# Halves of four batches side by side: three groups per expert stage, and the window attention split in two

### What does this kernel compute?

```python
t = _to_tokens(x)                                    # [8, 1024, 128]
t = t + _L2_attn_ref(_ln_t(t), ...)
t = t + _L2_ffn_ref(_ln_t(t), ...)                   # gelu experts
t = t + _L3_attn_ref(_ln_t(t), ...)                  # windows of 32, shifted by 16
t = t + _L3_ffn_ref(_ln_t(t), ...)                   # silu experts
...
# _L2_ffn_ref
logits = xt @ Wr + br
top_p, top_idx = jax.lax.top_k(jax.nn.softmax(logits, axis=-1), 2)
weights = top_p / top_p.sum(axis=-1, keepdims=True)
xe = xn[None] * ln_g[:, None] + ln_b[:, None]
h = gelu(einsum('end,edh->enh', xe, W1) + b1)        # H = 512
y = einsum('enh,ehd->end', h, W2) + b2
# _L3_ffn_ref
h = silu(einsum('nc,ehc->neh', flat, w1)) * einsum('nc,ehc->neh', flat, w3)   # H = 341
out = einsum('ne,nec->nc', gates, einsum('neh,ech->nec', h, w2))
```

### What does the change do?

Both expert stages get three groups: 16, 16 and 32 tiles in the gelu stage (23, 23 and 39 units), 32, 20 and 12 in the silu stage (39, 27 and 19 units), 85 units each. Routing is done in two halves of four batches. In the gelu stage the first group is sent while the second half is still being routed. The window attention on batches 0 to 3 runs at the end of the gelu stage, while the last 32 tiles are fetched and added. Then comes the silu routing of batches 0 to 3 with the weight setup, then the window attention on batches 4 to 7 with the silu stage's first group sent beside it (from the fourth pair of tiles on, eight pairs each wait for a step of the attention), then the silu routing of batches 4 to 7. ScalarE takes half of the normalising or all of it, straight into the rows that are sent, where GpSimd copied them before; VectorE makes the low parts of the gelu weights, which GpSimd made. The probabilities are written over the logits. The tables of the attention (masks, turned weights) are made in the gelu routing block. The diff, cut to its core:

```diff
-GROUP_TILES = [8, 16, 24, 16]
-GROUPS = len(GROUP_TILES)
-GROUP_UNITS = [(2 * n * P + E * (UNIT - 1)) // UNIT for n in GROUP_TILES]
...
+class Plan:
+    def __init__(self, tiles, parts):
+        self.tiles, self.parts, self.groups = tiles, parts, len(tiles)
+        self.units = [(2 * n * P + E * (UNIT - 1)) // UNIT for n in tiles]
+        self.first_tile, self.first_unit = ([sum(n[:g]) for g in range(self.groups + 1)] for n in (tiles, self.units))
+        self.all_units = self.first_unit[-1]
+        self.group_of = [g for g, n in enumerate(self.units) for _ in range(n)]
+        assert all(n % SEND == 0 for n in tiles)
+        assert [(self.first_tile[a], self.first_tile[b]) for a, b in parts] == [(0, PT), (PT, TT)]
+    def of_groups(self, scratch):
+        return [scratch[n][self.units[:g].count(n)] for g, n in enumerate(self.units)]
+GELU_PLAN = Plan([16, 16, 32], [(0, 2), (2, 3)])
+SILU_PLAN = Plan([32, 20, 12], [(0, 1), (1, 3)])
...
+    def turn_batch(self, pe, b):
+        pe.wait_ge(self.by_scalar, b + 1)
+        part = b // PB
+        if self.share[part]:
+            pe.wait_ge(self.by_vector, sum(PB for p in range(part) if self.share[p]) + b % PB + 1)
+        if b >= 2:
+            pe.wait_ge(self.uT_ready, b - 1)
+        for j in range(NT):
+            done = pe.transpose(self.turn[b % 2][j // 4][:, P * (j % 4):P * (j % 4) + P],
+                                self.normed[:, b * NT + j, :], self.ident[:, :])
+        done.then_inc(self.turn_ready, 1)
...
+def send_group(pool, plan, g, normed, places, sorted_rows, sent, pace={}):
+    for at in range(plan.first_tile[g], plan.first_tile[g + 1]):
+        if at % 2 == 0 and (at - plan.first_tile[g]) // 2 in pace:
+            pool.wait_ge(*pace[(at - plan.first_tile[g]) // 2])
+        for r in range(2):
+            pool.indirect_dma_start(
+                out=sorted_rows[g], out_offset=bass.IndirectOffsetOnAxis(ap=places[:, at, r:r + 1], axis=0),
+                in_=normed[:, at, :], in_offset=None).then_inc(sent[g], 16)
+        if at % 2 == 1:
+            pool.wait_ge(sent[g], (at + 1 - plan.first_tile[g]) * 2 * 16)
...
-        for start, tiles in ((52, range(FIRST_TILE[2])), (FIRST_UNIT[3] + self.TO_DOWN + 6, range(*FIRST_TILE[2:4]))):
-            for i, n in enumerate(tiles):
+        for start, g in self.adds:
+            for i, n in enumerate(range(self.plan.first_tile[g], self.plan.first_tile[g + 1])):
...
+            def _(pool):
+                route.constants_of(pool)
+                tables.gpsimd(pool)
+                pool.wait_ge(route.placed, 1)
+                send_group(pool, plan, 0, normed, places, group_rows, sent)
...
+            def _(pe):
+                pe.wait_ge(setup.loaded[3], 32)
+                route.turn_batch(pe, 0)
+                for b in range(PB):
+                    if b + 1 < PB:
+                        route.turn_batch(pe, b + 1)
+                    route.score_batch(pe, b)
+                route.turn_batch(pe, PB)
+                route.turn_batch(pe, PB + 1)
+                route.score_batch(pe, PB)
+                route.count_part(pe, 0)
+                route.turn_batch(pe, PB + 2)
+                route.score_batch(pe, PB + 1)
+                route.turn_batch(pe, PB + 3)
+                pe.wait_ge(route.placed, 1)
+                setup.tensor(pe, route.totals, route.ahead)
+                tables.tensor(pe, route.totals)
+                route.score_batch(pe, PB + 2)
+                route.score_batch(pe, PB + 3)
+                route.count_part(pe, 1)
...
+            def _(dve):
+                steps = Steps(dve, route.steps_sem)
+                route.norm.take_stats(dve, tokens, 0)
+                route.norm.finish(dve, steps, 0)
+                for b in range(PB):
+                    route.normalise_by_vector(dve, b)
+                route.norm.take_stats(dve, tokens, 1)
+                for b in range(PB):
+                    route.take_scores(dve, b)
+                route.norm.finish(dve, steps, 1)
+                dve.wait_ge(setup.loaded[3], 32)
+                route.place(dve, steps, 0)
+                for b in range(PB, PB + 2):
+                    route.take_scores(dve, b)
+                setup.vector(dve)
+                for b in range(PB + 2, B):
+                    route.take_scores(dve, b)
+                route.place(dve, steps, 1)
...
+        units = Units(t, kind, plan, sent, w_up, w_down, up_bias, down_bias, ident, tokens, normed, gates, places,
+                      owners, group_rows, group_results, "gx_", banks, ((46, 0), (60, 1)))
+        window = WindowAttention(t, "w1_", tables, tokens, 0, PB, banks, normed[:, :, :])
...
+            units.add_until(dve, TT)
...
+                def _(pe):
+                    setup.turn_router(pe, route.totals)
+                    setup.tensor(pe, 0, route.totals, route.ahead)
+                    route.turn_batch(pe, 0)
+                    for b in range(PB):
+                        if b + 1 < PB:
+                            route.turn_batch(pe, b + 1)
+                        route.score_batch(pe, b)
+                    setup.tensor(pe, 1, route.totals, route.ahead)
+                    route.count_part(pe, 0)
+                    pe.wait_ge(route.placed, 1)
+                    setup.tensor(pe, 2, route.totals, route.ahead)
...
+                def _(dve):
+                    steps = Steps(dve, route.steps_sem)
+                    route.steps = steps
+                    route.norm.take_stats(dve, tokens, 0)
+                    route.norm.finish(dve, steps, 0)
+                    for b in range(PB):
+                        route.normalise_by_vector(dve, b)
+                    for b in range(PB):
+                        route.take_scores(dve, b)
+                    route.place(dve, steps, 0)
...
+                window = WindowAttention(Tools(nc, second), "w2_", tables, tokens, PB, B, banks, normed[:, PT:TT, :])
+                block = second.enter_context(nc.Block())
+                @block.gpsimd
+                def _(pool):
+                    send_group(pool, plan, 0, normed, places, group_rows, sent,
+                               {3 + i: (window.mixed_ready, i + 1) for i in range(2 * PB)})
...
+                def _(pe):
+                    window.tensor(pe, ())
+                    route.turn_batch(pe, PB)
+                    for b in range(PB, B):
+                        if b + 1 < B:
+                            route.turn_batch(pe, b + 1)
+                        route.score_batch(pe, b)
+                    route.count_part(pe, 1)
...
+                def _(dve):
+                    window.vector(dve)
+                    steps = route.steps
+                    route.norm.take_stats(dve, tokens, 1)
+                    route.norm.finish(dve, steps, 1)
+                    for b in range(PB, B):
+                        route.normalise_by_vector(dve, b)
+                    for b in range(PB, B):
+                        route.take_scores(dve, b)
+                    route.place(dve, steps, 1)
...
+                      group_rows, group_results, "sx_", banks, ((49, 0), (77, 1)))
...
-            units.send(pool)
+            for g in range(1, plan.groups):
+                send_group(pool, plan, g, normed, places, group_rows, sent)
...
```

More of the change, by code:

```diff
@@ L177, in _ @@
             fills = 0
-            for rows in sorted_rows:
+            for rows in [x for several in sorted_rows.values() for x in several]:
                 for at in range(0, rows.shape[0], 8 * P):
@@ L932 @@
 SEND = 4
-GROUP_TILES = [8, 16, 24, 16]
-GROUPS = len(GROUP_TILES)
-GROUP_UNITS = [(2 * n * P + E * (UNIT - 1)) // UNIT for n in GROUP_TILES]
-FIRST_TILE, FIRST_UNIT = ([sum(n[:g]) for g in range(GROUPS + 1)] for n in (GROUP_TILES, GROUP_UNITS))
-NU = FIRST_UNIT[-1]
-assert sum(GROUP_TILES) == TT and NU % 4 == 0 and all(n % SEND == 0 for n in GROUP_TILES)
 BIG = 3.0e38
 ROUND = 1.5 * 2.0 ** 23
+PB = B // 2
+PT = TT // 2
+class Plan:
[11 more added lines that the diff above has]
+SILU_PLAN = Plan([32, 20, 12], [(0, 1), (1, 3)])
 class Expert:
@@ L1258, in __init__ @@
         self.result_units = [x.rearrange("(u p k) c -> u p (k c)", p=P, k=KT) for x in sorted_results]
-        self.group_of = [g for g, n in enumerate(GROUP_UNITS) for _ in range(n)]
         chunks = len(kind.chunks)
@@ L1276, in __init__ @@
         self.alone = 0 if kind.gelu else 1
-        self.sent = [t.sem(f"{tag}sent{g}") for g in range(GROUPS)]
         self.fetched = [t.sem(f"{tag}fetched{i}") for i in range(2)]
@@ L1527, in __init__ @@
         self.raw = t.sbuf("g_raw_up", [P, E, width])
-        self.full = [t.sbuf(f"g_full{i}", [P, width]) for i in range(2)]
         self.scale = t.sbuf("g_scale", [P, E])
@@ L1531, in __init__ @@
         self.bias = t.sbuf("g_bias", [E * self.chunks, P])
-        self.loaded = [t.sem(f"g_loaded{i}") for i in range(3)]
+        self.loaded = [t.sem(f"g_loaded{i}") for i in range(4)]
```

(119 more changed lines are left out.)

893 lines of the change are left out of this document (474 added, 419 removed).

### What does the profiler show before the change?

The page is one execution under the profiler, slowest core; times in us unless marked ns, Lnnn a source line. Parts: engine busy times, 40 slices in busy tenths (PEclk is TensorE's granted clock), DMA queues, the critical chain, the costliest instruction groups (busy, mean ns, idle before and its releaser), DMA issues. The chain is left out here.

```text
span 1728.8 us, 33586 instructions
## 1 busy us (share of the span) xinstructions
PE 1308.5 (76%) x12216; PEld 1118.4 (65%) x12216; DVE 1029.1 (60%) x2452; ACT 517.3 (30%) x1169; POOL 643.6 (37%) x645
## 2 busy tenths in 40 slices
PE   6999986165932999999986688849239999799950
PEld 3555565165922988888885355537239999789950
DVE  3777756998661343445455677564626677577841
ACT  3444420121201444444443233215012323222220
POOL 3000000241506656655344500014066666654554
PEclk9999997597555999999998689856569999899975
DMA  7200000002002333333221100021022333233331
GB/s 283 101 0 1 1 4 4 0 1 79 32 0 71 108 106 108 104 100 104 86 86 57 39 3 3 4 48 52 0 72 100 105 111 109 84 101 94 95 130 56
DMA packets 90551, 114.08 MB, mean 66 GB/s; under 512 B 18982, under 2 KB 74146, under 8 KB 90402
## 3 DMA queue, kind: packets, MB, share of 16 engines
q1 hardware_dynamic: 70818, 66.41, 12.3%
q0 software_dynamic: 19584, 45.65, 8.2%
HBM read 54.84 MB, written 57.15 MB: 65 GB/s over the span
## 5 line engine op out<-in xcount | busy, mean ns | idle before, releaser
L1298 POOL DMA_INDIRECT sorted_rows<-s_normed,s_places x128 | 145.2, 1134 | 120.2 <-DMA sorted_rows<-s_normed,s_places 50.6
L1392 PE MATMUL g_bank<-g_w_down,gx_hT 128*128 x1472 | 184.0, 279 | 0.7 <-ACT gx_hT L1417 0.7
L1392 PEld LDWEIGHTS g_bank<-g_w_down,gx_hT 128*128 128x128 f32 x1472 | 176.8, 197 | 0.9 <-issue 0.9
L1298 POOL DMA_INDIRECT sorted_rows<-g_normed,g_places x128 | 131.4, 1027 | 122.1 <-DMA sorted_rows<-g_normed,g_places 52.0
L1316 POOL DMA_INDIRECT sx_fetch<-sorted_results,s_places x128 | 134.5, 1051 | 108.7 <-DMA sx_fetch<-sorted_results,s_places 58.9
L1316 POOL DMA_INDIRECT gx_fetch<-sorted_results,g_places x128 | 126.2, 986 | 130.5 <-DMA gx_fetch<-sorted_results,g_places 49.4
L1357 PE MATMUL s_bank<-sx_xT_high,sx_w_now 128*128 128x256 f32 x552 | 164.4, 298 | 1.8 <-DVE sx_hT L1462 1.2
L1358 PE MATMUL s_bank<-sx_xT_low,sx_w_now 128*128 128x256 f32 x552 | 156.1, 283 | 0.0
L1359 PE MATMUL s_bank<-sx_xT_high,sx_w_now 128*128 128x256 f32 x552 | 156.0, 283 | 0.0
L1392 PE MATMUL s_bank<-s_w_down,sx_hT 128*128 x1104 | 144.4, 281 | 7.7 <-issue 5.4
L1417 ACT ACTIVATE gx_hT<-g_bank,gx_b_now 128x256 f32<-128x256 f32 x368 | 144.2, 485 | 4.4 <-PE g_bank L1392 3.9
(11 more groups left out here) (390 smaller groups left out, 2902.0 us busy)
## 6 DMA issues: line engine op xcount, KB each, us to landing
gx_xq<-sorted_rows SPq DMA_DIRECT2D x92, 128.0 KB
sorted_results<-gx_yq SPq DMA_DIRECT2D x92, 128.0 KB
sx_xq<-sorted_rows SPq DMA_DIRECT2D x92, 128.0 KB
sorted_results<-sx_yq SPq DMA_DIRECT2D x92, 128.0 KB
sorted_rows<-zeros POOLq DMA_DIRECT2D x20, 512.0 KB, 12.9
feats<-in_x SPq DMA_DIRECT2D x8, 512.0 KB, 6.1
out<-s_normed SPq DMA_DIRECT2D x16, 256.0 KB
g_raw_up<-in_L_ffn_W SPq DMA_DIRECT2D x1, 2048.0 KB, 10.8
```

The lines of the kernel that those rows point to most:

```text
L1298: pool.indirect_dma_start(out=self.sorted_rows[g], out_offset=bass.IndirectOffsetOnAxis(ap=places[:, at, r:r + 1], axis=0), in_=self.norme ...
L1392: done = pe.matmul(down[u % 2][:, P * k:P * k + C], hT[u % 2][0:width, i, P * k:P * k + P], self.w_down[0:width, bass.ds(e, 1), i, :].rear ...
```

### How fast was the old version?

| what | value |
|---|---|
| median of three runs | 1728.18 us (1722.07 to 1733.16) |
| profiled execution, own time | 1730.6 us |
| its span in the profile | 1728.8 us |
| PE busy | 1308.5 us (76%) |
| DVE busy | 1029.1 us (60%) |
| POOL (GpSimd) busy | 643.6 us (37%) |
| ACT busy | 517.3 us (30%) |
| mean granted TensorE clock | 0.846 of full |

### Faster or slower?

Run time went down by 2.8%.

The changed kernel took 1677.88 us (median of 9 runs, 1671.11 to 1690.27) against 1727.88 us before (10 runs): ratio 0.9716, 95% interval 0.9689 to 0.9742, so 50 us or 2.8% faster. The forecast was 1670 us, within 1643 to 1700. The profiled execution took 1681.75 us (span 1680.0 us, before 1728.8 us). Busy time fell from 1308.5 to 1282.1 us on TensorE and from 1029.1 to 983.6 us on VectorE.

The account below looks back on a forecast made before the run. It took TensorE as the limit in the expert stages and GpSimd's scatters and gathers, 3.3 us a tile, around them. Terms 55 + 10 + 13 + 26 + 3 - 29 - 17 gave 61 us gained, about 1668; predicted 1670 us, range 1643 to 1700.

Parts of the forecast that it names:

- Units: Both expert stages: seven fewer units each at 3.9 us save 27 us in the silu stage and 28 in the gelu stage.
- a dip: Silu stage: a pause in TensorE's work (14.40 of 25 us busy) goes, as 32 tiles cover later sends; 10 us gained.
- TensorE is full: Expert stages: TensorE is the limit, busy 25.00 of 25 us.
- The gelu stage's first send: Gelu routing: 16 tiles (53 us) are sent beside the second routing half; 3 us gained after fixed steps paid twice.
- its routing: Silu routing: two halves take 72 + 57 = 129 us against 103 whole, plus 3 for blocks; 29 us lost.
- The attention: Window attention: about 215 us whole becomes about 130 us for the first half and 102 for the second; 17 us lost.
- the gather's own pace: First attention half: it goes as fast as 32 tiles are gathered, 13.3 us per four, about 130 us with ends.
- sends slow VectorE: Second attention half: with full-length routing halves and 4.2 us units, about 1745 us; slower by over 1% got chance 0.02.
- The tail: End of the silu stage: the last group shrinks from 16 to 12 tiles; 13 us gained.

### Why was the prediction right, and which of its steps missed?

**The time.** 1670 us was forecast and 1677.88 us measured; a gain of 58 us against 50. The gain has the sources that were named, but several terms were mis-sized and their errors nearly cancelled: the attention came out 46 us worse than forecast and all the rest together 34 us better. That the total is so close is in part luck. By the two profiles (48.8 us apart) 113 us are gained, 63 us are given back in the attention, and the stretch starts 2 us later.

**Main cause: fewer units, once first sends are hidden.** Rounding eight experts up to whole units costs seven units per group, so three groups in place of four save seven per stage. The spans of the units fell from 381.8 and 380.9 us to 349.3 and 333.6 us, 80 us together. With four groups put back in the changed kernel the spans grew again by 36 and 33 us and the kernel lost 20 us of its 50 (ratio 0.9832 for 0.9716), as the shorter last gathers gave some back. With three groups alone in the kernel before, 73 us of units were saved and the kernel became 12 us slower (ratio 1.0068), because larger groups put 27 us more ahead of the first gelu unit, 24 us more on the silu routing and first send, 25 us more behind the last unit and 16 us more on the attention. So routing and attention in halves, with four groups, bring 29 us, and three groups add 20 us to that, where without the halves they cost 12. The halves make room for large groups.

**Units were forecast at -55 us and -10 us for a dip; -80 us came.** The forecast took 3.9 us a unit, the mean pace, and one pause for late sends. Seven units less were worth 36 us in the gelu stage and 33 us in the silu stage, by the run with four groups put back: 5.1 and 4.7 us each, more than the mean pace, and no run shows why. The forecast's reading that TensorE is full held for the silu units alone; beside scatters and gathers in the gelu stage it was busy 22 to 23 of 25 us, before and after. In the silu stage the kernel before had two dips, 14.40 of 25 us busy from 1475 to 1500 and 21.18 from 1325 to 1350. Neither shows where the first group sent has 32 tiles, or 16 as with three groups alone in the kernel before. That the small first group of 8 tiles caused them is likely, and no run shows it by itself.

**The gelu stage's first send was forecast at -3 us; -18 us came.** The step that failed is the length of the first routing half. The forecast leaves it about 71 us (the whole took 100.8 us, and of 30 us gained the eight more tiles to send take back 27). It took 53.8 us, so the first scatter started at 473.6 for 518.7 us, 45 us earlier. The silu stage agrees: its routing grew from 103 to 120 us in two pieces (70.6 and 49.3), by 17 us where 29 had been forecast. The change also moved normalising from GpSimd to ScalarE and part of the weight setup to VectorE, and no run parts that from the halving.

**The attention was forecast at +17 us; +63 us came.** This is the large miss, and the term that failed most is what a pass costs at its ends. The forecast allowed 130 us for the first pass and 102 us for the second. With its own paces (13.3 and 10.6 us, seven intervals each) that leaves 37 and 28 us for ends. They are 53 and 56 us: 15 to 17 us ahead of the first step and 36 to 41 us from the start of the last step to the end, in which the engines wait for each other and TensorE is at the lower of its two clocks (granted 0.50 from 1197 to 1233, which is 1.2 GHz). These ends are about 45 of the 51 us by which the two passes ran over. The kernel before had the same ends, 54 us, once. With the attention in one pass of eight batches it took 248 us in place of 283.5, so the second pass costs 36 us; it is worth it, because without it the send of 32 tiles stood open, silu routing took 57 us longer and the kernel about 13 us more (22 by the profiles).

Second, the first pass was put down to the gather's own pace of 13.3 us per four tiles. It runs at 14.8 us a step, 10 us more over seven intervals, and for another reason. VectorE never waits for a gather there, and GpSimd once waits 7.7 us for an add. It is the presence of gathers that makes the steps long: with the gathers left out and the adds kept the steps took 10.5 us and the kernel 40 us less (ratio 0.9483); with the adds left out and the gathers kept they took 14.3 us and the kernel gained nothing (0.9708). The time is lost on TensorE: over seven steps it idles 30.0 us beside gathers and 19.1 us without, and is busy 73.0 us in place of 53.9, at a granted clock of 0.70 in place of 0.84. The kernel before showed it too: 13.4 us a step beside its last gathers and adds, 10.3 us after them.

**The pacing of sends was not in the sum at all, and it is worth 42 us.** The forecast did not mention it, and named "sends slow VectorE" as the way to lose. With the 32 tiles sent back to back the second half's steps took 15.1 us in place of 10.1 and the kernel 1725.92 us, a ratio of 0.996 for 0.9716. The danger was right and the engine wrong: VectorE does the same 103 instructions in 44.6 us as in 44.8, while TensorE idles 15 us more and is busy 20 us longer for the same number of products, at a granted clock of 0.69 for 0.83. Ahead of its small products it idled 26.9 us for nothing recorded while sends went out, and 5.7 us over the seven steps when the sends come in pairs, one per step.

**The tail was forecast at -13 us; -5 us came.** The step that failed is that a last group of 12 tiles for 16 shortens the wait behind the last unit by its four tiles. GpSimd gathers from 1444.5 us to the end with no pause longer than 4 us, and the second group's last gather is issued at 1627.3 us, 11 us after the last down product starts; the last 12 tiles wait for that, not for their units. The end of the kernel is now set by the time at which the first group of results is stored and by 64 tiles' gathers, 226 us.

**What stays open** is why TensorE idles beside indirect DMA, and whether GpSimd's issuing or the moving rows do it, as the runs take away both together. The gaps of 0.4 us between groups of five small products look like instructions that come late. The Trainium skill ("Runtime: NRT & Kernel Launch", section "Instruction fetch mechanics") says that an engine's sequencer fetches its instructions by its own DMA queue in blocks of 16 KiB, mostly hidden. The trace agrees with the block (96 packets of the instruction queue carry 1.57 MB, 16 KB each). Whether these fetches come late, or the sequencer is held up in another way, no run here tells.

### What carries over to other kernels?

When a fixed cost per group is cut by larger groups, first make work that can run beside the larger group's first transfer and its last one; alone, the cut only moves time into waits. Before a pipeline is split in two, read its ends from the trace, from the first instruction to the first step and from the last step to the end: they are paid again. Where one engine issues indirect DMAs back to back beside another's rows of 128 tiny products, look for idle time without a recorded cause, and pace the DMAs by steps of the other pipeline, as far as they have slack.

### What did the runs show of the hardware?

- Indirect DMA from GpSimd without pacing (four issues of 0.95 us, one every 1.25 us, then a wait of 1.5 us or more; 38 to 42 GB/s, 11 to 15% of the DMA engines' time) raised a step of the attention from 10.1 to 15.1 us while the VectorE transposes in them kept their 716 ns. In one row of small products TensorE idled 0.36 to 0.42 us after every five products of 32 by 32 and their weight loads. Two tiles per step did nearly no harm: 10.1 us a step, against 10.3 us in the kernel before with no indirect DMA.
- The granted clock is lower in the same steps: 0.84 without gathers, 0.70 and 0.74 with them, 0.69 with unpaced sends against 0.83 with paced ones. The Trainium skill ("TensorE: Matmul & The Clock Gate", section "Part 1: The HAM clock gate") says that a monitor sets the clock by how busy TensorE has been of late. The rows agree, as TensorE idles more in the slow steps (30.0 us of 103 beside gathers, 19.1 us of 73 without), and no run parts the cost of the idling from that of the clock.
- The silu stage's expert units, with rows of 256-column products, kept TensorE busy 25.00 of 25 us at full clock beside the same scatters (1350 to 1400). The gelu stage's units, which use the same kind of products, did not: 110.3 of 125 us busy beside scatters (575 to 700), 49.3 of 50 us with GpSimd at rest (825 to 875). So tiny products lose most, but they are not alone, and no run shows what makes the two stages differ.
